# Two mixture-of-experts layers: rows sorted by expert through DRAM in place of all experts on all rows

**Trace summary.** One profiled execution on the slowest core, in us unless ns is written; L12 is line 12 of the kernel. 1 busy time (PEld: TensorE's weight loads), 2 busy tenths in 40 slices (PEclk: granted clock), 3 DMA queues, 4 the chain that ended last, 5 costly groups with the idle time before them and its releaser, 6 DMA issues. The chain is left out here.

```text
span 2201.2 us, 28724 instructions
## 1 busy us (share of the span) xinstructions
PE 1818.6 (83%) x8962; PEld 1364.7 (62%) x8962; DVE 1655.4 (75%) x2602; ACT 1057.8 (48%) x2032; POOL 919.7 (42%) x625
## 2 busy tenths in 40 slices
PE   2999999995999999996999999993666668885665
PEld 2777677674677776764767677772344358884344
DVE  3888888876667777763787888874897589994995
ACT  1866676664445555551766666762332511111332
POOL 2244443434222222221344444432465178893564
PEclk6999999997799999995999999996788789997887
DMA  3100000000000000000000000000000001111001
GB/s 82 53 1 1 1 0 1 0 1 0 1 1 0 0 0 0 0 1 0 1 1 1 0 0 0 0 1 10 1 0 0 7 1 20 19 19 20 1 0 39
DMA packets 37983, 15.50 MB, mean 7 GB/s; under 512 B 20512, under 2 KB 35728, under 8 KB 37904
## 3 DMA queue, kind: packets, MB, share of 16 engines
q1 hardware_dynamic: 35824, 14.54, 2.7%
q10 hardware_dynamic: 2080, 0.02, 0.1%
HBM read 10.36 MB, written 4.19 MB: 7 GB/s over the span
## 5 line engine op out<-in xcount | busy, mean ns | idle before, releaser
L471 DVE TENSOR_TENSOR moe_hl<-moe_h,moe_hh 128x512 fp32r<-128x512 f32 x512 | 414.7, 822 | 162.1 <-ACT moe_h L379 155.4
L378 ACT ACTIVATE moe_hh<-moe_up,moe_bias_t 128x512 fp32r<-128x512 f32 x384 | 266.0, 693 | 258.3 <-PE moe_up L303 245.4
L379 ACT ACTIVATE moe_h<-moe_up,moe_bias_t 128x512 f32<-128x512 f32 x512 | 344.1, 691 | 29.1 <-PE moe_up L303 28.6
L575 POOL TENSOR_TENSOR moe_acc<-moe_acc,moe_prod 128x512 f32<-128x512 f32 x96 | 134.1, 1397 | 272.3 <-DVE moe_prod L479 269.3
L301 PE MATMUL moe_up<-moe_xth,moe_w1h 128*128 128x512 f32 x512 | 225.6, 441 | 0.0
L302 PE MATMUL moe_up<-moe_xtl,moe_w1h 128*128 128x512 f32 x512 | 208.6, 407 | 0.0
L303 PE MATMUL moe_up<-moe_xth,moe_w1l 128*128 128x512 f32 x512 | 207.2, 405 | 0.0
L314 PE MATMUL moe_op<-moe_hl,moe_w2h 128*128 128x512 f32 x512 | 207.0, 404 | 0.0
L313 PE MATMUL moe_op<-moe_hh,moe_w2h 128*128 128x512 f32 x512 | 206.8, 404 | 0.0
L315 PE MATMUL moe_op<-moe_hh,moe_w2l 128*128 128x512 f32 x512 | 206.2, 403 | 0.0
L1776 POOL TENSOR_TENSOR attn_v<-attn_e,attn_qkvw 128x1536 f32<-128x1536 f32 (+1 forms) x32 | 136.9, 4299 | 31.7 <-ACT attn_e L1833 19.0
(11 more groups left out here) (310 smaller groups left out, 4473.3 us busy)
## 6 DMA issues: line engine op xcount, KB each, us to landing
moe_raw_w<-in_L_ffn_w_dram SPq DMA_DIRECT2D x16, 256.0 KB, 3.2
scratch<-attn_ow SPq DMA_DIRECT2D x64, 32.0 KB, 1.7
attn_back<-scratch SPq DMA_DIRECT2D x8, 256.0 KB, 2.8
out_dram<-const_x SPq DMA_DIRECT2D x1, 2048.0 KB, 8.7
ssm_setup_rows<-in_L_attn_W_in_dram SPq DMA_DIRECT2D x6, 128.0 KB
attn_p_wq<-in_L_attn_w_qkvw_dram SPq DMA_DIRECT2D x1, 256.0 KB, 2.6
fp_setup_w<-in_L_ffn_w_down_dram SPq DMA_DIRECT2D x1, 176.0 KB, 2.4
ssm_setup_wo_rows<-in_L_attn_W_out_dram SPq DMA_DIRECT2D x1, 128.0 KB
```

Source lines behind the costliest of these rows:

```text
L378: nc.scalar.activation(hh[:, b, :], up[:, bank, :], ACT.Gelu, bias=m.b1_t[:, s:s + 1])
L379: nc.scalar.activation(h[:, b, :], up[:, bank, :], ACT.Gelu, bias=m.b1_t[:, s:s + 1]).then_inc(m.h_ready, 1)
L471: nc.vector.tensor_tensor(hl[:, b, :], h[:, b, :], hh[:, b, :].bitcast(FP32), ALU.subtract)\
L575: nc.gpsimd.tensor_tensor(acc[:, u, :], acc[:, u, :], prod[:, e % 2, :], ALU.add).then_inc(m.acc_done, 1)
```

**Starting point.**

| what | value |
|---|---|
| time, median of 3 | 2198.13 us (2188.86 to 2198.22) |
| profiled execution, its time / its span | 2202.91 us / 2201.2 us |
| busy over the span: PE, DVE, ACT, POOL | 83%, 75%, 48%, 42% |
| mean granted TensorE clock | 0.894 |
| 128x512 operations, mean: ACT Gelu; DVE low part; DVE cast; POOL add | 691; 822; 506; 1397 ns |
| POOL memset of 128x128 | 0.20 us |
| DMA issue to landing: 256 KB of weights; 2048 KB store of the output | 3.2 us; 8.7 us |

**Reference program.**

```python
def _moe_forward(x, gate_w, gate_b, w1, b1, w2, b2, ln_g, ln_b):   # D, F, E, TOP_K = 128, 512, 8, 2
    logits = (x @ gate_w + gate_b) / TEMP
    topk_vals, topk_idx = jax.lax.top_k(logits, TOP_K)
    keep = jax.nn.one_hot(topk_idx, E, dtype=jnp.bool_).any(-2)
    masked = jnp.where(keep, logits, -jnp.inf)
    gate_probs = jax.nn.softmax(masked, axis=-1)
    h = jnp.einsum('bsd,edf->bsef', x, w1) + b1
    h = jax.nn.gelu(h, approximate=False)
    expert_out = jnp.einsum('bsef,efd->bsed', h, w2) + b2
    out = jnp.einsum('bse,bsed->bsd', gate_probs, expert_out)
    mu = out.mean(-1, keepdims=True)
    var = out.var(-1, keepdims=True)
    return (out - mu) / jnp.sqrt(var + EPS) * ln_g + ln_b
...
x = x + 0.5 * _L0_ffn_ref(_layernorm(x, axis=-1), ...)     # expert layer 0
x = x + _L0_attn_ref(_layernorm(x, axis=-1), ...)
x = x + 0.5 * _L0_ffn_ref(_layernorm(x, axis=-1), ...)     # expert layer 1
...
```

**Change tried.** An expert layer becomes three parts, one after the other. `moe_route` normalises all rows, picks two experts for each, gives each pair of row and expert a position in its expert's region of a DRAM array, and writes 64 groups of 128 rows of 132 floats there by indirect DMA; it fills the ends of the regions with padding rows and makes a table of blocks. `moe_blocks` goes through 23 blocks of 512 slots (16 would hold the 8192 pairs, 7 more allow for part-filled ones): it loads a block and its expert's weights (128 x 2056 floats), turns it by matmul with the identity, runs the same 4 steps for one expert, turns the result back and writes it by 4 indirect DMAs to a second DRAM array in the order of pairs. `moe_combine` reads two rows for each row of `x`, weights, normalises and adds them. The weights are split into high and low parts once, in the first layer, and kept in DRAM. The core of the diff, added lines alone (a line that stands in both is mostly left out):

```diff
--- before.py
+++ after.py
...
+TOP = 2
+PAIRS_ALL = TOP * TILES * P
+NB = PAIRS_ALL // CW + E - 1
+REGION = TILES * P // CW + 1
...
+    m.pad = sb("pad", [P, E + PAD_BLOCKS, CT, XROW])
...
+                nc.gpsimd.memset(m.pad[:, :, :, :], 0.0).then_inc(sem["pool"], 1)
...
 def moe_layer(nc, k, layer):
+    with ExitStack() as ctx:
+        sb, ps = stage_tools(nc, ctx, f"moe{layer}")
+        t = Names()
+        t.gates = sb("gates", [P, TILES, TOP])
+        t.tab = sb("tab", [P, 2 * NB + E], INT32)
+        t.w = sb("w", [P, WBUFS, WROW], FP32R)
+        moe_route(nc, k, layer, t)
+        moe_blocks(nc, k, layer, t)
+        moe_combine(nc, k, layer, t)
+def moe_route(nc, k, layer, t):
...
                 if layer == 0:
+                    for e in range(E):
+                        sp.wait_ge(m.pack_ready, e + 1)
+                        sp.dma_start(m.wpack[e], m.pack[:, e % RAW, :].bitcast(FP32)).then_inc(m.packed[e % RAW], 16)
+                        if e + RAW < E:
+                            load_w1(m, sp, e + RAW)
+                            load_w2(m, sp, e + RAW)
+                sp.wait_ge(m.tab_ready, 2 * (layer + 1))
+                for e in range(E):
+                    at = sp.value_load(t.tab[0:1, 2 * NB + e:2 * NB + e + 1], min_val=0, max_val=((E - 1) * REGION + REGION - 1) * CW)
+                    sp.dma_start(m.xg[ds(at, CW), :].rearrange("(p t) d -> p t d", p=P), m.pad[:, e, :, :]).then_inc(m.padded, 16)
+                sp.wait_ge(m.padded, 16 * E * (layer + 1))
+                sp.wait_ge(m.pad_set, 16 * PAD_BLOCKS)
+                sp.wait_ge(m.scattered, 16 * TOP * TILES * (layer + 1))
+                for u in range(RAW):
+                    sp.wait_ge(m.packed[u], 16 * (E // RAW))
...
+                def select(c):
+                    u, tiles = c % 2, slice(CT * c, CT * c + CT)
+                    a, b, ties, picks = lg[:, u, :, :], lg2[:, u, :, :], tie[:, u, :, :], pick[:, u, :, :]
+                    dve.wait_ge(m.logit_done, base + c + 1)
+                    if c >= 2:
+                        dve.wait_ge(m.pre_done, base + c - 1)
+                    ch = Chain(dve, m.dve_sel, 13 * (base + c))
+                    ch.link(nc.vector.tensor_tensor(a, lgp[:, u, 0:CT * E].rearrange("p (t e) -> p t e", e=E),
+                                                    m.gate_b[:, :].unsqueeze(1).broadcast_to([P, CT, E]), ALU.add))
+                    ch.link(nc.vector.tensor_scalar(a, a, 1.0 / TEMP, None, ALU.mult))
+                    for j, value in enumerate((a, b)):
+                        ch.link(nc.vector.tensor_reduce(tops[:, j, tiles], value, AX.X, ALU.max))
+                        ch.link(nc.vector.tensor_tensor(ties, value, over_tiles(tops[:, j, tiles]), ALU.is_equal))
+                        ch.link(nc.vector.tensor_tensor(picks, ties, m.prefer[:, :].unsqueeze(1).broadcast_to([P, CT, E]), ALU.mult))
+                        ch.link(nc.vector.tensor_reduce(best[:, u, :], picks, AX.X, ALU.max))
+                        ch.link(nc.vector.tensor_tensor(one[:, u, j, :, :], picks, over_tiles(best[:, u, :]), ALU.is_equal))
+                        if j == 0:
+                            ch.link(nc.vector.scalar_tensor_tensor(b, one[:, u, 0, :, :], FAR, a, ALU.mult, ALU.add))
+                    assert ch.n == 13
+                    nc.vector.tensor_tensor(kept[:, u, :, :], one[:, u, 0, :, :], one[:, u, 1, :, :], ALU.add).then_inc(m.kp_ready, 1)
...
+                def positions(c):
+                    u, tiles = c % 2, slice(CT * c, CT * c + CT)
+                    dve.wait_ge(m.pre_done, base + c + 1)
+                    n = 4 * (base + c) + 1
+                    nc.vector.tensor_tensor(place[:, u, :, :], pre[:, u, 0:CT * E].rearrange("p (t e) -> p t e", e=E),
+                                            m.region[:, :].unsqueeze(1).broadcast_to([P, CT, E]), ALU.add).then_inc(m.dve_pos, 1)
+                    dve.wait_ge(m.dve_pos, n + 1)
+                    nc.vector.tensor_tensor(part[:, u, :, :, :], one[:, u, :, :, :],
+                                            place[:, u, :, :].unsqueeze(1).broadcast_to([P, TOP, CT, E]), ALU.mult)\
+                        .then_inc(m.dve_pos, 1)
+                    dve.wait_ge(m.dve_pos, n + 2)
+                    nc.vector.tensor_reduce(where[:, :, tiles], part[:, u, :, :, :], AX.X, ALU.add).then_inc(m.dve_pos, 1)
+                    dve.wait_ge(m.dve_pos, n + 3)
+                    nc.vector.tensor_copy(idx[:, :, tiles], where[:, :, tiles]).then_inc(m.idx_ready, 1)
...
+                moments(1)
+                for c in range(CHUNKS):
+                    if c + 1 < CHUNKS:
+                        scale(c + 1)
+                    select(c)
+                    running(c)
+                    if c + 2 < CHUNKS:
+                        moments(c + 2)
+                    positions(c)
+                    if layer == 0:
+                        weight_lo(c)
+                tables()
+                gates()
...
+                for c in range(CHUNKS):
+                    pool.wait_ge(m.rows_ready, base + c + 1)
+                    pool.wait_ge(m.idx_ready, base + c + 1)
+                    for i in range(CT * c, CT * c + CT):
+                        for j in range(TOP):
+                            nc.gpsimd.indirect_dma_start(m.xg[:, :], bass.IndirectOffsetOnAxis(ap=idx[:, j, i:i + 1], axis=0),
+                                                         rows[:, j, i, :], None).then_inc(m.scattered, 16)
+                pool.wait_ge(m.scattered, 16 * TOP * TILES * (layer + 1))
...
+def moe_blocks(nc, k, layer, t):
...
+            @block.sync
+            def _(sp):
+                blocks = m.xg.rearrange("(n p t) d -> n p t d", p=P, t=CT)
+                for b in range(NB):
+                    g = g0 + b
+                    if b >= XBUFS:
+                        sp.wait_ge(m.xin_done, g - XBUFS + 1)
+                        sp.wait_ge(m.returned[b % XBUFS], CT * loaded(b - XBUFS, XBUFS))
+                    at = sp.value_load(t.tab[0:1, b:b + 1], min_val=0, max_val=E * REGION + PAD_BLOCKS - 1)
+                    sp.dma_start(xb[:, b % XBUFS, :, :], blocks[ds(at, 1)].rearrange("n p t d -> (n p) t d")).then_inc(m.x_in[b % XBUFS], 16)
+                    if b >= WBUFS:
+                        sp.wait_ge(m.down_done, FC * (g - WBUFS + 1))
+                        sp.wait_ge(m.osb_ready, g - WBUFS + 1)
+                    e = sp.value_load(t.tab[0:1, NB + b:NB + b + 1], min_val=0, max_val=E - 1)
+                    sp.dma_start(t.w[:, b % WBUFS, :].bitcast(FP32), m.wpack[ds(e, 1)].rearrange("n p w -> (n p) w"))\
+                        .then_inc(m.w_in[b % WBUFS], 16)
...
+                def turn_in(b):
+                    g = g0 + b
+                    pe.wait_ge(m.x_in[b % XBUFS], loaded(b, XBUFS))
+                    if b:
+                        pe.wait_ge(m.xtl_ready, g)
+                    for i in range(CT):
+                        done = nc.tensor.transpose(tin[:, i * P:(i + 1) * P], xb[:, b % XBUFS, i, 0:D], k.ident[:, :])
+                    done.then_inc(m.xin_done, 1)
...
+                def up_part(b, f):
+                    g, w, u = g0 + b, t.w[:, b % WBUFS, :], b % 2
+                    s = FC * g + f
+                    bank = up[:, f % UP_BANKS, :]
+                    if f == 0:
+                        pe.wait_ge(m.xtl_ready, g + 1)
+                        pe.wait_ge(m.w_in[b % WBUFS], loaded(b, WBUFS))
+                    if b:
+                        pe.wait_ge(m.h_ready, s - UP_BANKS + 1)
+                    hi, lo = w[:, W1H + f * P:W1H + (f + 1) * P], w[:, W1L + f * P:W1L + (f + 1) * P]
+                    nc.tensor.matmul(bank, hi, xth[:, u, :], start=True, stop=False)
+                    nc.tensor.matmul(bank, hi, xtl[:, u, :], start=False, stop=False)
+                    nc.tensor.matmul(bank, lo, xth[:, u, :], start=False, stop=True).then_inc(m.up_done, 1)
+                def down_part(b, f):
+                    g, w = g0 + b, t.w[:, b % WBUFS, :]
+                    bank, i = op[:, b % 2, :], (FC * b + f) % HBUFS
+                    pe.wait_ge(m.hl_ready, FC * g + f + 1)
+                    if f == 0 and b >= 2:
+                        pe.wait_ge(m.osb_ready, g - 1)
+                    hi, lo = w[:, W2H + f * P:W2H + (f + 1) * P], w[:, W2L + f * P:W2L + (f + 1) * P]
+                    nc.tensor.matmul(bank, hi, hh[:, i, :], start=f == 0, stop=False)
+                    nc.tensor.matmul(bank, hi, hl[:, i, :], start=False, stop=False)
+                    nc.tensor.matmul(bank, lo, hh[:, i, :], start=False, stop=f == FC - 1).then_inc(m.down_done, 1)
+                turn_in(0)
+                for s in range(FC * NB + LAG):
+                    b, f = divmod(s, FC)
+                    if f == AT_IN and b + 1 < NB:
+                        turn_in(b + 1)
+                    if f == AT_OUT and b >= 2:
+                        turn_out(b - 2)
```

(162 more changed lines are left out.)

652 lines of the change are left out of this document (306 added, 346 removed).

**Estimate beforehand.** It took PE to set the blocks' pace, other engines and loads hidden, routing and combining in line. Layers of 361 and 376 us plus 15 us setup made 752 against 996 us, hence 1954, lowered to 1945 us, range 1850 to 2070.

**Outcome.** The edit cost 8.6% of the run time.

The time went from 2193.5 us to 2382.1 us, medians of four runs each: the ratio is 1.0864, with a 95% interval of 1.0827 to 1.0901. The change made the kernel slower by 189 us, where the prediction had it faster by about 250 us.

The account below looks back on a forecast made before the run.

Parts of the forecast that it names:

- the price of a block: Block stage: 24 matmuls 5.6 us plus eight turns, 7.2 us, with stalls about 8.6 us; 23 blocks 198 us.
- the same share of stalls as before: Block stage: stalls as in the old kernel take a block from 7.2 us to about 8.6 us.
- filling and draining: Ends of the block stage in each expert layer: some 20 us on top of 198 us for 23 blocks.
- eight turns: PE in each block: eight turns of 128 columns, estimated at 0.2 us each.
- Routing and combining: Before and after the blocks: routing some 95 us a layer, 110 in the first; combining 48 us with its ends.
- an indirect DMA of 128 rows: GpSimd in routing: estimated 1.2 to 1.5 us each, eight a chunk, 10 to 12 us a chunk.
- splitting the weights: First layer's routing also splits the weights: 110 us there against some 95 us a layer.
- The case that the prediction named for a slower kernel: Indirect DMAs holding GpSimd 3 us or more bound routing and blocks: 2250 us; slower had chance 0.07.
- The transfers hid: Block stage: loads of a block, 1.3 MB, come near 6 us and hide.
- the padding tile: Setup: clearing 12144 floats a partition adds some 15 us.

**Why the prediction was wrong.**

The main cause: the blocks passed one at a time, at 20 us each, through a ring of waits, and the prediction, which forecast 1945 us where 2382.1 us were measured, had priced only the work in a block. The load of a block waited until the block four places ahead had been returned to DRAM, since the return took its row numbers out of the same buffer. With those row numbers copied to a small tile of their own, and a fourth buffer for weights, the kernel took 1870.5 us, 512 us less than the change as it stood and 15% less than the kernel before (ratio 0.8501, 0.8463 to 0.8540).

- **The step that failed is the price of a block:** 7.2 us of matmuls and turns (transposes by matmul), 8.6 us with the same share of stalls as before, 198 us for 23 blocks and 218 us with filling and draining. The share of stalls was carried over from a kernel whose weights and input lay in SBUF; a wait for a free buffer had no term in the sum. In the new stage a block goes through two transfers and four engines and back, and the number of buffers sets how many blocks are on that way at once. The trace has all parts of one ring: 3.5 us from the turn of a new block to the turn of a finished one, 5.1 us until VectorE copies it, 6.1 us of copy and four indirect DMAs, 2.1 us until the new load is issued, 2.8 us until its turn: 19.6 us. The 23 blocks with their ends took 435.9 us in the first layer and 433.5 us in the second instead of 218: 433 us too much in all, and the time missed the forecast by 437. That the two agree so well is in part luck: the other misses, each under 10 us, nearly cancel.
- **A second ring stood behind the first.** With six buffers for blocks in place of four the kernel took 1971.2 us and the three weight buffers set 9.0 us a block; with four for weights besides, 1897.8 us. Four weight buffers without the first repair left 2381.3 us (one run).
- **The work itself was priced somewhat too high.** In the fastest version, with the row numbers in their own tile and four weight buffers, PE was busy 99% of a 100 us stretch, 6.5 us a block where the prediction had 8.6: the same matmul pace of 0.23 us, eight turns in some 0.7 us where 1.6 us were estimated, and hardly a stall.
- **Routing and combining came out near.** They took 104.7 us and 49.5 us in the first layer, against 110 and 48 forecast; an indirect DMA of 128 rows held GpSimd for 1.26 us from one to the next, inside the estimate of 1.2 to 1.5 us, and the 64 of that layer went out one after the other from 52.5 to 133.7 us. In part this is luck: the second layer's routing took 102.9 us (1107.3 to 1210.2) against 95, so the 15 us that the first was given for splitting the weights hardly showed, and covered 8 us that were missing elsewhere. The case that the prediction named for a slower kernel, an indirect DMA that holds GpSimd for 3 us or more, did not come: the time came out on that side by another way.
- **The transfers hid once the buffers let them.** The weights of a block landed 6.0 us after issue, where 6 us had been estimated for weights and rows together. With the weights of every block loaded twice the fastest version grew from 1870.5 to 1902.6 us only. The 80 GB/s of the change followed from the wait.
- **The clock followed too.** The granted clock was 0.66 in most windows of 20 us while the blocks passed, with waits of 11 us in each, and matmuls behind such a wait started 0.43 us apart for some 4 us, against 0.23 us later in the same block. In the fastest version it was 1.00 between 200 and 300 us. The slow start lengthened the ring (the turn of a finished block came 3.5 us after that of a new one, against 1.8 us with six buffers for blocks) but didn't make it.
- **A slip of size:** the padding tile has 15 blocks of 528 floats a partition, 7920, and not the 12144 that the prediction had; its clearing took 6.8 us and the setup grew by 8.7 us, not 15.

The return costs the ring more in issuing than in flight: 6.1 us for the copy and the four indirect DMAs on GpSimd, one behind the other, and 2.1 us from there to the next load. The page of the profile lists 2.2 us as the median from the issue of an indirect DMA, 64 KB here, to its landing:

```profile
moe_z<-ffn_orow,ffn_xb POOLq DMA_INDIRECT x184, 2.2
```

The Trainium skill, page "DMA: Bandwidth & Descriptors", section "Anatomy of one DMA — SWDGE (gpsimd) path", gives a fixed 2.0 us for a DMA from GpSimd, most of it the receipt of the last write, plus bytes over 436 GB/s. By that page 64 KB would take 2.15 us, an estimate; the trace agrees with its 2.2 us. With more traffic it does not: the median was 3.0 us in the fastest version and 5.5 us with the weights loaded twice, and there the measurement counts.

**What to carry to other kernels.**

When work that lay in SBUF goes out to DRAM and back, price a stage twice: by its busiest engine, and by each buffer's way round, from the wait that frees it through every transfer and every in-order engine back to that wait, divided by the number of blocks on the way. Look at what else lives in a buffer; here 2 KB a partition stayed occupied for the sake of four integers, and a small copy of them alone was worth 397 us, against 301 us for the best of three changes in the order of the engines' work. And take the whole ring down before judging a buffer: the fourth weight buffer was worth nothing beside the slower ring and 114 us without it.

**What the runs showed of the hardware.**

A VectorE operation stood still beside a long GpSimd memset, once. In the setup of the change an operation that took 156 ns before the change took 6.81 us, as long as the memset of the padding tile beside it (timelines of DVE and of POOL):

```profile
25.20 6.81 DVE L214 TENSOR_SCALAR moe_ln_b<-moe_ln_b 128x128 f32<-128x128 f32 x1
```

```profile
25.15 6.78 POOL L189 MEMSET moe_pad<- 128x7920 f32 x1
```

The Trainium skill, page "SBUF — State Buffer", section "SBUF: two separate sides", says that the port pair which GpSimd and VectorE share is an exclusive lock that one instruction keeps to its end. These two rows agree; no run here separated the lock from other causes.

The layer between the two expert layers, whose code is the same in all versions, took 488.3 us before (530.6 to 1018.9), 478.7 us with the change, 468.5 us with six buffers and 485.2 us with six and four. What goes with it is the clock granted to TensorE in that stretch: 0.92, 0.94, 0.97 and 0.93, in the same order, and over all twelve traces a shorter layer never has a lower clock (488.3 us at 0.92 to 468.5 us at 0.97). Why the clock differs there was not tried; differences under some 20 us between the versions above should be read with that in mind.
